# Writing out the three-pass hardware loop of a fused attention and feed-forward kernel

## The diff under test

The loop over `body` becomes a loop of the program that builds the kernel: the steps are emitted three times, with `i` the numbers 0, 1 and 2. It is done on all engines, in the function that walks the lists and in the transfer queue's own loop. The lists and the orders stay.

```diff
             def walk(eng, one, later):
                 for st in own_order(first, later):
                     one(st, 0)
-                with eng.Fori(0, ITER - 1) as i:
+                for i in range(ITER - 1):
                     for st in own_order(body, later):
                         one(st, i)
                 for st in own_order(last, later):
@@
-                    with sp.Fori(0, ITER - 1) as i:
+                    for i in range(ITER - 1):
 
                         wait_full(sp, body[0]["use"] - 1, i)
                         fetch(i * 2 + 2)
```

## What the kernel has to compute

```python
def local_attention(q, k, v):
    b, h, n, d = q.shape
    w = n // WINDOW
    bq = q.reshape(b, h, w, WINDOW, d) * QK_SCALE
    ...
    bk, bv = (look_around(bk), look_around(bv))
    ...
    sim = jnp.einsum('bhwid,bhwjd->bhwij', bq, bk)
    mask = (i < j) | (i > j + WINDOW) | (j == -1)
    sim = jnp.where(mask, -jnp.finfo(sim.dtype).max, sim)
    attn = jax.nn.softmax(sim, axis=-1)
    out = jnp.einsum('bhwij,bhwjd->bhwid', attn, bv)
    return out.reshape(b, h, n, d)

def _layer(x, wqkv, qs, ksc, wo, lg, lb, w1, b1, w2, b2):
    h = shift_token(x)
    q, k, v = jnp.split(h @ wqkv, 3, axis=-1)
    ...
    q = l2norm(q) * qs
    k = l2norm(k) * ksc
    q, k = rotary_xpos(q, k)
    o = local_attention(q, k, v)
    x = x + o.transpose(0, 2, 1, 3).reshape(b, n, INNER) @ wo
    h = shift_token(x)
    h = (h - mu) / jnp.sqrt(var + 1e-05) * lg + lb
    a, g = jnp.split(h @ w1 + b1, 2, axis=-1)
    h = a * jax.nn.gelu(g, approximate=False)
    return x + h @ w2 + b2
```

## The kernel as it stood

| quantity | value |
|---|---|
| time, median of 3 runs (lowest to highest) | 1814.92 us (1814.35 to 1815.34) |
| span of the profiled execution | 1816.9 us |
| TensorE matmul busy | 1683.9 us (93%), 8519 instructions |
| VectorE busy | 1078.9 us (59%), 2980 instructions |
| ScalarE busy | 908.6 us (50%), 2193 instructions |
| instructions on record | 28033 |
| transfers of the two instruction queues | 73 packets, 1.20 MB; 69 packets, 0.57 MB |
| chain that ended last | TensorE 73%, VectorE 5%, issue 3%, ScalarE 3% of the span |

### Its profile

One profiled execution on the slowest core, in us unless ns is written; L12 is line 12 of the kernel. 1 busy time (PEld: TensorE's weight loads), 2 busy tenths in 40 slices (PEclk: granted clock), 3 DMA queues, 4 the chain that ended last, 5 costly groups with the idle time before them and its releaser, 6 DMA issues.

```text
span 1816.9 us, 28033 instructions
## 1 busy us (share of the span) xinstructions
PE 1683.9 (93%) x8519; PEld 1011.6 (56%) x8521; DVE 1078.9 (59%) x2980; ACT 908.6 (50%) x2193; POOL 171.0 (9%) x278
## 2 busy tenths in 40 slices
PE   5879997799999999899999998999999999999996
PEld 2468885455555555455555554555555555555565
DVE  7763333566666666467666665666666656566652
ACT  2213332466464646374746473647473737474731
POOL 5024432010100010000100010001000000000000
PEclk8759998799999999999999999999999999999998
DMA  7724443010000010100000101001001000000000
GB/s 232 279 61 143 128 124 102 29 48 1 27 10 1 1 61 10 37 1 16 21 1 1 53 19 37 1 5 32 1 1 47 1 24 1 1 1 1 1 24 12
DMA packets 59078, 72.31 MB, mean 40 GB/s; under 512 B 16628, under 2 KB 44872, under 8 KB 58808
## 3 DMA queue, kind: packets, MB, share of 16 engines
q1 hardware_dynamic: 50088, 58.77, 9.8%
q0 software_dynamic: 5344, 10.72, 2.4%
q10 hardware_dynamic: 3504, 1.06, 0.2%
HBM read 50.61 MB, written 19.92 MB: 39 GB/s over the span
## 4 chain that ended last, share of the span: by engine, by line
PE 73%; DVE 5%; issue 3%; ACT 3%; DMA 0%; POOL 0%; ACTq 0%; DVEq 0%; POOLq 0%
PE pj L1523 18%; PE pj L1611 17%; PE pj L1617 8%; PE pj L1589 6%; PE sp L1547 5%; PE ob L1572 5%; PE sp L1557 4%; PE pj L1531 3%; PE pj L1513 1%; PE pj L1581 1%; DVE ssum L1806 1%; DVE direct L1816 1%; PE pj L1595 1%; PE pj L1599 1%; PE pj L1623 1%
## 5 line engine op out<-in xcount | busy, mean ns | idle before, releaser
L1523 PE MATMUL pj<-wqkv,xT 128*128 128x512 f32 x768 | 348.4, 604 | 6.1 <-issue 5.5
L1611 PE MATMUL pj<-xsq,w 128*128 128x512 f32 (+3 forms) x748 | 325.2, 579 | 7.0 <-DVE hid L1890 4.5
L1692 ACT ACTIVATE prob<-prob,nm 128x256 f32<-128x256 f32 (+1 forms) x512 | 239.2, 469 | 65.9 <-DVE nm L1829 65.7
L1523 PEld LDWEIGHTS pj<-wqkv,xT 128*128 128x128 f32 x768 | 146.3, 194 | 179.7 <-issue 179.7
L1829 DVE CUSTOM_DVE_ANT_0 prob<-sp,mask 128x256 f32<-128x256 f32 (+1 forms) x512 | 167.9, 384 | 112.5 <-issue 112.5
L1611 PEld LDWEIGHTS pj<-xsq,w 128*128 128x128 f32 (+1 forms) x748 | 135.4, 191 | 137.0 <-issue 128.1
L1557 PEld LDWEIGHTS sp<-ident,prob 128*128 128x128 f32 x896 | 107.7, 142 | 91.7 <-issue 71.0
L1572 PE MATMUL ob<-pT,vv 128*64 128x128 f32 x1792 | 120.6, 280 | 28.0 <-DVE pT L1425 21.7
L1617 PE MATMUL pj<-hid,w 128*128 128x512 f32 (+3 forms) x340 | 140.5, 568 | 1.2 <-DVE hid L1890 1.2
L1557 PE MATMUL sp<-ident,prob 128*128 128x128 f32 x896 | 128.9, 276 | 12.4 <-ACT prob L1692 12.2
L1795 DVE TENSOR_TENSOR direct<-qkraw,tabs 128x1024 f32<-128x1024 f32 x64 | 78.3, 1223 | 90.9 <-ACT qkraw L1663 90.9
(11 more groups left out here) (301 smaller groups left out, 2268.5 us busy)
## 6 DMA issues: line engine op xcount, KB each, us to landing
w1x<-w_folded SPq DMA_DIRECT2D x72, 128.0 KB, 2.6
slots_y<-yt SPq DMA_DIRECT2D x36, 256.0 KB, 2.2
x1tok<-in_x_dram SPq DMA_DIRECT2D x10, 512.0 KB, 4.3
w1m<-in_L_ffn_w_dram SPq DMA_DIRECT2D x8, 512.0 KB, 6.8
w2m<-in_L_ffn_w_dram SPq DMA_DIRECT2D x8, 512.0 KB, 8.8
x_after_moe<-x1tok SPq DMA_DIRECT2D x8, 512.0 KB
x1out<-x_after_moe SPq DMA_DIRECT2D x8, 512.0 KB, 3.5
out_dram<-x1out SPq DMA_DIRECT2D x7, 512.0 KB, 2.9
```

The lines of the kernel that those rows point to most:

```text
L1523: mm = pe.matmul(o[:, :], xs(s, c, w * P, P), wqkv[:, l, c, k * INNER:(k + 1) * INNER], start=(c == 0), stop=(c == DC - 1))
L1611: mm = pe.matmul(o[0:P if j == NJ - 1 else HJ[j], 0:tn], cols, h[:, c, t0:t1], start=(c == 0), stop=(c == DC - 1))
L1692: ins = a.activation(prob[:, g % 4, hh, 0:n], prob[:, g % 4, hh, 0:n], ACT.Exp, bias=nm[:, g % 4, hh:hh + 1], scale=-1.0, accum_out=rs[:, ...
```

## Measured

Change in run time: -0.35%.

The kernel with the loop written out takes 1808.47 us (median of six runs, 1807.81 to 1809.37), against 1814.63 us (1813.89 to 1815.52, six runs) for the kernel before: 6.16 us less, a ratio of 0.9965 with a 95% interval of 0.9953 to 0.9976.

What follows compares the result with a forecast made beforehand. TensorE was taken to bound the attention part. 1814.92 us less 10.37 us for two jumps gave 1804.55; with 1.5 us for waits on constants it predicted 1803 us, with 1796 to 1808 for 8 cases in 10.

Steps and rivals of the forecast that it cites:

- The main cause of the gain: End of the loop body: TensorE's jump back to its start, taken twice, is removed; idle and slow restart, 5.8 us for one.
- The price of the jumps: Passes 2 and 3, entered by a jump, against pass 1, entered by falling through: 6.02 and 4.35 us, 10.37 together.
- All of it lies on TensorE: Attention part: all 10.37 us of the jumps is TensorE's time and moves the end one for one, to 1804.55 us.
- waits on constants: Waits on register values become waits on constants; TensorE's short gaps ahead of the value product could shrink, by 1.5 us.
- TensorE's short gaps ahead of the value product: TensorE's gaps without a visible cause there, 5.8 us in 14 pieces, could shrink; 1.5 us was taken.
- The other side: Written-out code stalls twice in each pass as it is brought in, six at 6.02 us: 1840.7 us; slower had chance 0.02.

## Review

### Why the prediction was wrong

**The main cause of the gain** was named rightly. The kernel gets 6.16 us faster (1814.63 to 1808.47 us) because TensorE, the engine that bounds the attention part, no longer jumps back. At each of the two jumps it stood idle for 2.83 and 2.68 us and ran slowly afterwards. With the loop written out on TensorE alone the kernel took 1808.71 us against 1815.75 us, the same ratio as the whole change, 0.9965; with it written out on all engines but TensorE it took 1816.22 us, a ratio of 1.0001.

**Why a jump costs idle time.** Only the taken jump costs. Where the loop is left and the jump is not taken, the next projection starts 0.92 us behind the start of the transposes, as in straight code (0.93 us). TensorE's instruction queue moved 16, 17 and 16 packets in the three passes before, and 14, 14 and 15 after, so the loop's body was brought in again in every pass. At the first jump one of these packets starts at 760.65 us, as the idle begins (760.67), and takes 1.25 us of the 2.83 us; what fills the rest is not shown. The Trainium skill, Runtime: NRT & Kernel Launch, "Instruction fetch mechanics", says that a taken branch whose target is not in the small window already loaded must have it fetched before execution goes on. This case agrees, at 2.64 to 3.05 us for each jump in the four profiles in which the clock had not fallen ahead of it.

**The price of the jumps** was put at 10.37 us, by comparing the passes that a jump leads into with the first pass. That was sound for the profile it was read from: in the stretch from the start of the loop's first projection to the start of the projection behind the loop, this profile has 5.51 us of idle and 4.55 us of slow restarts, 10.06 us together. A second execution had 11.88 us; the part that varies most is the clock behind the jump, at 0.50 over the first 3.6 us of a restart.

**The step that failed** is "All of it lies on TensorE, the engine that sets the end, so 1814.92 becomes 1804.55", and the further 1.5 us taken for waits on constants. The jumps' time was on that engine, but about 4 us of it came back on the same engine in two ways, and for the first the prediction had no term.

- The clock falls elsewhere. Ahead of one value product in each group of four windows TensorE waits 1.45 us for VectorE's copy, before the change and after it. Inside the loop's stretch neither of the two profiles of the kernel before shows the clock falling there. The profile after has two such falls (granted clock 0.51 over 3.5 us), 2.60 us together, and a second execution has three, 3.89 us. When this wait was filled with ten transposes whose output is overwritten, no fall was left in the written-out kernel, and its stretch took 1089.13 us instead of 1091.65 us. The prediction took the kernel before without its jumps as the length of the kernel after; that kernel had no such fall to read a price from.
- The waits on constants. They were credited with 1.5 us of gain; the written-out code lost about that much. Without jumps and falls the three passes take 1087.6 us in the kernel before and 1089.05 us in the kernel after. With the loop written out on TensorE alone they take 1087.5 us, with it written out on the other engines alone 1089.3 us, so the loss belongs to the other engines' code. TensorE's short gaps ahead of the value product, which were to shrink, went from 5.8 to 6.5 us in total; they stayed at 5.8 us with TensorE alone written out and were 6.5 us with the others alone. The longer gap comes from ScalarE: it starts a copy behind TensorE's product 0.055 us later in straight code than in the loop, and TensorE's gap is 0.46 us instead of 0.41 us, at 12 places of the stretch. The trace before already had both, 0.46 us in the straight code ahead of the loop and behind it, 0.41 us in the loop.

In the two first profiles the stretch is 10.06 less 2.60 less 1.46, that is 6.00 us, shorter; the 1.46 us are what is left over, so this sum closes by construction. The times differ by 6.16 us. The forecast of 1803 us was 5.5 us too low, and the measured 1808.47 us lies just outside the range that ended at 1808.

**The other side**, that the written-out code might stall as it is brought in, did not come about: the profile after has no gap of TensorE without a visible cause longer than 0.5 us in the attention part.

The Trainium skill, TensorE: Matmul & The Clock Gate, "Part 1: The HAM clock gate", says that the clock knows two states, 1.2 and 2.4 GHz, and depends on how busy the engine has been recently. The rows agree: the granted clock was 0.50 and 0.51 behind a jump and a wait, and 1.00 over the stretches between the marks of the three passes after; with the wait filled it fell nowhere in the written-out kernel's passes.

Two things stay open. Why the falls take these places is not known: the same wait of 1.45 us was followed by a fall at one place and by none at the next, and two of the three places of the second execution were quick in the first. There was no fall at the 24 such places of the two profiles of the kernel before, and there were 13 at the 48 places of the four profiles with the loop written out wholly or in part and the wait open. Three of these came while TensorE still ran its loop, two of them far from a jump. So it isn't shown whether the written-out code invites the falls or the jumps kept them away. And of the 1.5 us that the other engines' code lost, ScalarE's later start explains 0.66 us; why it starts later, whether for the constants or for something else in straight code, and what makes up the rest, was not found.

### What to carry to other kernels

Read a hardware loop's price at the jump itself, on the engine that bounds the kernel, and write the loop out there; here writing out TensorE alone brought the gain (ratio 0.9965), and writing out the others brought none (1.0001). Look in the kernel's own straight code, ahead of the loop and behind it, for what written-out code will cost: a gap that is 0.41 us in the loop stood there at 0.46 us. Before the price is booked as a gain, look at the other waits of the same engine, and allow for a fall of the clock there, because a pass without a fall need not stand for the others. Don't take one profiled execution's span as the kernel's time: the two spans differed here by 10.6 us, the times by 6.16 us.

### What the runs showed of the hardware

- A jump back cost TensorE 2.64 to 3.05 us of idle where the work ahead of it ran at full clock. Where that work had been slowed by a fall of the clock, only 1.61 us were left: the packet that brings code in had started 1.30 us ahead of the idle, and from its start to the restart it took 2.90 us, against 2.85 us at the first jump of the kernel before. Part of the jump's cost lay under work that was already queued.
- At the eight jumps of the four profiles with the loop on all engines, TensorE's instruction queue started a 16 KB packet between 0.05 us ahead of the start of the idle and 0.31 us behind it; the packet took 0.88 to 1.42 us.
- Behind the jump the first 12 matmuls took 6.83 to 8.47 us instead of 5.32 us. Where the clock had already fallen shortly before the jump, they took 5.41 us.
- A wait of 1.45 us cost 1.24 to 1.32 us more when the clock fell behind it: in two to five places of the stretch where the loop was written out, wholly or in part, and the wait was open, and in none of the three profiles in which it was filled.
- With the engines other than TensorE written out, with constants in their waits, three passes took about 1.5 us more than with their loops, which work each value out from a register. ScalarE started a copy 0.092 us behind the end of TensorE's product in straight code and 0.037 us behind it in the loop.
